# A graph layer on one core: every node's product with W1 made two batches before the end, with a plain node order

### Which function is being tuned?

```python
h = jnp.maximum(_layernorm(x, axis=-1), 0.0)
# _L0_gnn_ref(h, ...)
ea = edge_attr @ W_edge.T + b_edge
src, dst = (edge_index[0], edge_index[1])
msg = jax.nn.relu(x[src] + ea)            # x is h here
aggr = jax.ops.segment_sum(msg, dst, num_segments=N_NODES)
h = (1.0 + eps) * x + aggr
h = jax.nn.relu(h @ W1.T + b1)
return h @ W2.T + b2
# the layer's result is x + that
```

### What does the change do?

The last batches become two, of 18 and 12 tiles, in place of three. After the sums of batch 39 are in `acc`, PE multiplies all nodes by W1 (20 matmuls on two PSUM banks), and ACT copies the products to `z_all`, between its relus of the first and second side of batch 40. DVE begins the sums of batch 40 only when all is copied. The sums of the last two batches are copied from PSUM to `agg_sb`, multiplied by W1 on their own (`fold_ps`), and added to `z_all`. At the end ACT reads `z_all` and writes bias and relu back into `acc`, 625 nodes in one instruction, and PE multiplies by W2. Node order is plain, so a run of the reload and of the stores is one node of 384 bytes. At the start ACT normalises four chunks and DVE one, and the second ten of the first gathers wait for the statistics of the first thirty columns.

```diff
-LAST_SIDES = (8, 5, 2)
+LAST_SIDES = (9, 6)
+FOLDED = 2
 SLOTS = 2
 NODE_PARTS = 125
 NODE_RUN = 5
 LN_COLS = 10
 LN_PARTS = ((0, 10), (10, 30), (30, 50))
-ACT_CHUNKS = 3
+ACT_CHUNKS = 4
 RAW_PARTS = ((0, 10), (10, 20))
 BASE_COLS = 4
+FIRST_BURST = 10
 BOUND_ROWS = 96
 Z_SPLIT = 320
 BASE_FROM = 2
-HIDDEN_ONES_AT = 16
+ONES_AT = 16
...
+    FOLD = BATCHES - FOLDED
...
-        hidden = sb("hidden", [D + 1, N])
+        z_all = sb("z_all", [D, N + WINDOW])
+        agg_sb = sb("agg_sb", [D, SIDES * WINDOW])
...
-        acc = sb("acc", [D, N + WINDOW])
+        acc = sb("acc", [D + 1, N + WINDOW])
...
-        x_by_block = x.rearrange("(w p i) d -> p w (i d)", p=NP, i=RUN)
-        out_dram = out.rearrange("(w p i) d -> p w (i d)", p=NP, i=RUN)
+        x_by_block = x.rearrange("(w i p) d -> p w i d", p=NP, i=RUN)
+        out_dram = out.rearrange("(w i p) d -> p w i d", p=NP, i=RUN)
...
-        hidden_by_run = hidden[0:D, :].rearrange("f (w i p) -> f w p i", p=NP, i=RUN)
-        acc_nodes = acc[:, 0:N].rearrange("f (p j) -> f j p", p=NP)
+        x_rows = h_all[:].rearrange("p (w i d) -> p w i d", w=BLOCKS, i=RUN)
...
-        z_banks = [[agg_ps, prep_ps[0]], [prep_ps[1], const_ps]]
+        fold_ps = prep_ps[0][0:D, 0:SIDES * WINDOW]
...
-                sp.dma_start(x_blocks[a:b, :, :], x_by_block[a:b, :, :]).then_inc(x_again_in, 16)
+                sp.dma_start(x_rows[a:b, :, :, :], x_by_block[a:b, :, :, :]).then_inc(x_again_in, 16)
 
             for c in range(BLOCKS):
                 sp.wait_ge(result_done, c + 1)
                 for a, b in spread:
-                    sp.dma_start(out_dram[a:b, c, :], x_blocks[a:b, c, :]).then_inc(stored, 16)
+                    sp.dma_start(out_dram[a:b, c, :, :], x_rows[a:b, c, :, :]).then_inc(stored, 16)
...
             first = [(s, t) for s in range(SIDES) for t in range(side[0])]
-            for s, t in first:
+            for s, t in first[:FIRST_BURST]:
+                gather(x, 0, s, t)
+            pool.wait_ge(norm_ready, 2)
+            for s, t in first[FIRST_BURST:]:
                 gather(x, 0, s, t)
             pool.wait_ge(src_rest_in, 16)
...
-            normalise(2)
+            for c in range(2, ACT_CHUNKS):
+                normalise(c)
...
+            def copy_hidden_sums():
+                for k in range(BLOCKS * len(z_parts)):
+                    n0, n1 = z_parts[k % len(z_parts)]
+                    at = k // len(z_parts) * BLOCK
+                    act.wait_ge(z_done, k + 1)
+                    nc.scalar.copy(z_all[:, at + n0:at + n1],
+                                   prep_ps[k % len(z_parts)][0:D, 0:n1 - n0]).then_inc(z_copied, 1)
+
             for c in range(BATCHES):
                 for i, (s, t0, t1) in enumerate(halves[c]):
+                    if c == FOLD and i == len(halves[c]) // 2:
+                        copy_hidden_sums()
                     act.wait_ge(added, adds_to[c] + i + 1)
...
-            act.wait_ge(hidden_ones_set, 1)
             act.wait_ge(late_weights_in, 16 * N_LATE_WEIGHTS)
+            act.wait_ge(z_final, 1)
             for c in range(BLOCKS):
-                for i, (n0, n1) in enumerate(z_parts):
-                    act.wait_ge(z_done, len(z_parts) * c + i + 1)
-                    nc.scalar.activation(hidden_by_run[:, c, n0 // RUN:n1 // RUN, :],
-                                         z_banks[c % 2][i][0:D, 0:n1 - n0].rearrange("f (p i) -> f p i", i=RUN),
-                                         ACT.Relu, bias=b1_col[:, 0:1]).then_inc(mlp_relu_done, 1)
+                nodes = slice(c * BLOCK, (c + 1) * BLOCK)
+                nc.scalar.activation(acc[0:D, nodes], z_all[:, nodes], ACT.Relu,
+                                     bias=b1_col[:, 0:1]).then_inc(mlp_relu_done, 1)
...
-                pe.wait_ge(relu_done, adds_to[c + 1])
-                if c == LAST:
+                if c < LAST:
+                    pe.wait_ge(relu_done, adds_to[c + 1])
+                else:
                     pe.wait_ge(tail_relu_done, 1)
+                if c == FOLD:
+                    pe.wait_ge(z_copied, len(z_parts) * BLOCKS)
                 with pe.Fori(0, span + 1, WINDOW):
                     this_window = pe.snap(window)
                     pe.wait_ge(select_made, this_window)
...
                         tail = c == LAST and s == SIDES - 1
                         for t in range(side[c]):
                             tile = s * side[c] + t
+                            if c == LAST and (s, t) in half_at[c]:
+                                pe.wait_ge(relu_done, adds_to[c] + half_at[c][(s, t)] + 1)
                             mm = pe.matmul(agg_ps[0:D, s * WINDOW:(s + 1) * WINDOW], msg[c % 2][:, tile * D:(tile + 1) * D],
                                            select[:, tile, :], start=(t == 0), stop=(t == side[c] - 1 and not tail))
                         if tail:
...
                                            select[0:TAIL, tiles_of[c], :], start=False, stop=True)
                     mm.then_inc(agg_done, 1)
                     pe.reg_add(window, window, 1)
+                    if c >= FOLD:
+                        pe.wait_ge(agg_copied, pe.snap(folds))
+                        pe.matmul(fold_ps, w1[:], agg_sb[:], start=True, stop=True).then_inc(fold_done, 1)
+                        pe.reg_add(folds, folds, 1)
+
+            def all_hidden_sums():
+                pe.wait_ge(late_weights_in, 16 * N_LATE_WEIGHTS)
+                pe.wait_ge(acc_summed, pe.snap(window))
+                for k in range(BLOCKS * len(z_parts)):
+                    n0, n1 = z_parts[k % len(z_parts)]
+                    at = k // len(z_parts) * BLOCK
+                    if k >= len(z_parts):
+                        pe.wait_ge(z_copied, k - len(z_parts) + 1)
+                    pe.matmul(prep_ps[k % len(z_parts)][0:D, 0:n1 - n0], w1[:], acc[0:D, at + n0:at + n1],
+                              start=True, stop=True).then_inc(z_done, 1)
 
             for c in range(BATCHES):
                 if 0 <= c - BASE_FROM < BASES:
                     turn_base(c - BASE_FROM)
                 if c >= 1:
                     sum_windows(c - 1)
+                if c == FOLD:
+                    all_hidden_sums()
                 if c + 1 < BATCHES:
                     if c == 0:
                         pe.wait_ge(ones_set, 2)
                     edge_features(c + 1)
             sum_windows(LAST)
 
-            def hidden_sums(c):
-                if c >= 2:
-                    pe.wait_ge(mlp_relu_done, len(z_parts) * (c - 1))
-                for i, (n0, n1) in enumerate(z_parts):
-                    pe.matmul(z_banks[c % 2][i][0:D, 0:n1 - n0], w1[:], acc[:, c * BLOCK + n0:c * BLOCK + n1],
-                              start=True, stop=True).then_inc(z_done, 1)
-
-            pe.wait_ge(late_weights_in, 16 * N_LATE_WEIGHTS)
-            pe.wait_ge(base_put, BASES)
-            pe.wait_ge(acc_summed, pe.snap(window))
-            hidden_sums(0)
-            pe.wait_ge(select_made, pe.snap(window))
+            pe.wait_ge(acc_ones_set, 1)
             for c in range(BLOCKS):
-                if c + 1 < BLOCKS:
-                    hidden_sums(c + 1)
-                pe.wait_ge(mlp_relu_done, len(z_parts) * (c + 1))
+                pe.wait_ge(mlp_relu_done, c + 1)
                 if c >= 4:
                     pe.wait_ge(result_done, c - 3)
                 for i in range(RUN):
-                    mm = pe.matmul(edge_ps[c % 2][c // 2 % 2][0:NP, i * D:i * D + WINDOW], hidden[:, (c * RUN + i) * NP:(c * RUN + i + 1) * NP],
+                    n0 = (c * RUN + i) * NP
+                    mm = pe.matmul(edge_ps[c % 2][c // 2 % 2][0:NP, i * D:i * D + WINDOW], acc[:, n0:n0 + NP],
                                    w2[:], start=True, stop=True)
...
-            def add_sums(s, first, at):
+            def add_sums(s, first, at, total, sums):
...
+                folded = c >= FOLD
+                total, sums = (z_all, prep_ps[0]) if folded else (acc, agg_ps)
+
+                def add_side_0(done, this_window):
+                    if folded:
+                        dve.wait_ge(fold_done, dve.snap(folds))
+                        dve.reg_add(folds, folds, 1)
                     dve.wait_ge(acc_summed, this_window)
-                    add_sums(0, firsts[0], done).then_inc(side_summed, 1)
-                    if c == LAST:
-                        dve.wait_ge(side_summed, this_window)
-                        add_sums(1, firsts[1], done).then_inc(acc_summed, 1)
+                    add_sums(0, firsts[0], done, total, sums).then_inc(side_summed, 1)
+
+                def add_side_1(done, this_window):
+                    dve.wait_ge(side_summed, this_window)
+                    add_sums(1, firsts[1], done, total, sums).then_inc(acc_summed, 1)
+
+                def next_select(done, this_window):
                     dve.reg_mov(over, span - done - WINDOW)
```

(67 more changed lines are left out.)

### What did one profiled run look like?

The page is one execution under the profiler, slowest core; times in us unless marked ns, Lnnn a source line. Parts: engine busy times, 40 slices in busy tenths (PEclk is TensorE's granted clock), DMA queues, the critical chain, the costliest instruction groups (busy, mean ns, idle before and its releaser), DMA issues.

```text
span 1312.4 us, 10042 instructions
## 1 busy us (share of the span) xinstructions
PE 660.3 (50%) x3518; PEld 558.2 (43%) x3518; DVE 318.0 (24%) x535; ACT 125.6 (10%) x227; POOL 788.0 (60%) x838
## 2 busy tenths in 40 slices
PE   0335555555164555526454552565255555165668
PEld 0234544444063454415443452455154444154566
DVE  5902222222032222212111121122012111021242
ACT  4001000000000010000000010010000000000114
POOL 6566666666656566674666665566746666646530
PEclk9997766666566666756666665667556666566688
DMA  7513322222222233232222241233322222222242
GB/s 196 141 35 78 78 64 65 65 65 63 64 56 65 61 86 71 65 69 53 63 65 65 65 93 29 61 83 74 69 53 63 65 65 64 67 55 64 68 98 74
DMA packets 37037, 93.36 MB, mean 71 GB/s; under 512 B 15477, under 2 KB 17977, under 8 KB 33051
## 3 DMA queue, kind: packets, MB, share of 16 engines
q1 hardware_dynamic: 10395, 51.86, 15.6%
q0 software_dynamic: 26592, 40.85, 14.7%
HBM read 87.85 MB, written 4.80 MB: 71 GB/s over the span
## 4 chain that ended last, share of the span: by engine, by line
PE 46%; issue 45%; DVE 4%; another core or an unknown queue 3%; DVEq 1%; DMA 1%; SPq 0%; ACT 0%
PE agg_ps L403 28%; PE edge_ps L354 16%; PE edge_ps L441 1%; PE prep_ps L381 1%; DVE select L564 1%; DMA x_all<-x_dram 1%; PE prep_ps L426 0%; DVE acc L574 0%; DVE stats L479 0%; DVE gathered L532 0%; DVE h_all L509 0%; DVE acc L589 0%; DVEq L593 0%; PE agg_ps L426 0%
## 5 line engine op out<-in xcount | busy, mean ns | idle before, releaser
L271 POOL DMA_INDIRECT gathered<-h_table,src_all x810 | 767.1, 947 | 454.1 <-issue 235.3
L403 PE MATMUL agg_ps<-select,msg 128*96 128x128 f32 x1660 | 391.7, 363 | 511.5 <-issue 503.0
L403 PEld LDWEIGHTS agg_ps<-select,msg 128*96 128x96 f32 x1660 | 302.8, 226 | 598.4 <-issue 593.3
L354 PE MATMUL edge_ps<-w_edge,edge_in 97*128 97x96 f32 x1660 | 242.9, 308 | 79.7 <-issue 67.3
L354 PEld LDWEIGHTS edge_ps<-w_edge,edge_in 97*128 97x128 f32 x1660 | 232.9, 223 | 86.3 <-issue 86.1
L642 DVE TENSOR_TENSOR msg<-edge_ps,gathered 128x480 f32<-128x480 f32 x168 | 97.8, 645 | 677.9 <-remote 641.5
L329 ACT ACTIVATE msg<-msg 128x480 f32<-128x480 f32 x168 | 95.6, 600 | 1130.3 <-DVE msg L642 1087.5
L564 DVE TENSOR_TENSOR select<-const_ps,dst_rel 128x2560 f32<-128x2560 f32 (+3 forms) x44 | 120.4, 2737 | 7.1 <-issue 6.5
L603 DVE TENSOR_SCALAR dst_rel<-dst_rel 128x20 f32<-128x20 f32 (+3 forms) x43 | 8.5, 198 | 260.0 <-remote 156.2
L589 DVE TENSOR_TENSOR acc<-acc,agg_ps 96x128 f32 x86 | 24.0, 279 | 10.6 <-issue 9.9
L271 POOL DMA_INDIRECT gathered<-x_dram,src_all x20 | 19.1, 954 | 7.0 <-issue 5.8
(11 more groups left out here) (60 smaller groups left out, 90.3 us busy)
## 6 DMA issues: line engine op xcount, KB each, us to landing
edge_in<-edge_t_dram SPq DMA_DIRECT2D x40, 960.0 KB
gathered<-h_table,src_all POOLq DMA_INDIRECT x810
x_all<-x_dram SPq DMA_DIRECT2D x5, 420.0 KB
h_table<-h_all SPq DMA_DIRECT2D x5, 420.0 KB
h_all<-x_dram SPq DMA_DIRECT2D x1, 2100.0 KB
out_dram<-h_all SPq DMA_DIRECT2D x10, 210.0 KB
edge_in<-edge_t_dram SPq DMA_DIRECT2D x1, 768.0 KB
dst_by_row<-dst_rows_dram SPq DMA_DIRECT2D x1, 480.0 KB
```

What stands on the lines that cost most here:

```text
L271: nc.gpsimd.indirect_dma_start(out=gathered[c % SLOTS][:, at:at + D], out_offset=None, in_=table, in_offset=bass.IndirectOffsetOnAxis(ap=s ...
L354: mm = pe.matmul(edge_ps[s][t0 // HALF_TILES][:, (t - t0) * D:(t - t0 + 1) * D], edge_in[c % SLOTS][:, tile * EDGE_TILE:(tile + 1) * EDGE_ ...
L403: mm = pe.matmul(agg_ps[0:D, s * WINDOW:(s + 1) * WINDOW], msg[c % 2][:, tile * D:(tile + 1) * D], select[:, tile, :], start=(t == 0), sto ...
```

### How long did it take before?

| what | value |
|---|---|
| median of 3 runs | 1306.55 us (1305.86 to 1311.38) |
| the profiled execution | 1314.24 us, span 1312.4 us |
| PE busy (matmuls) | 660.3 us, 50% |
| POOL busy | 788.0 us, 60% |
| DVE busy | 318.0 us, 24% |
| ACT busy | 125.6 us, 10% |
| granted PE clock, mean of the span | 0.677 |
| granted PE clock, 100 to 600 us | 0.65 |
| granted PE clock, 1284 to 1290 us / 1290 to 1310 us | 0.50 / 0.99 |

### What was expected?

Gathers pace the unchanged long middle (0.95 us plus 0.29 us to issue the next). Closing begins 14 us later, W1's removal returns 10 to 11 us, stores may cost 1 us: +5 us, so 1311.5 us, range 1302 to 1322.

### Did it help?

The kernel now needs 0.53% more time.

| | median | lowest to highest |
|---|---|---|
| before, 35 runs | 1311.38 us | 1304.15 to 1320.63 us |
| after, 35 runs | 1320.47 us | 1305.91 to 1336.21 us |

The ratio of after to before is 1.0053, with a 95% interval of 1.0033 to 1.0073: about 7 us slower. This ratio leaves out runs more than 1.5% above the fastest run of the same kernel (9 of the 35 after, none before). The medians of all runs, in the table, lie 9.1 us apart.

The account below looks back on a forecast made before the run.

Parts of the forecast that it names:

- The way to 1299 us: At the end: products at PE's full pace, 11 us, with edge products and selects hidden beside them; faster 0.13 overall.
- The products, forecast at 14 us: After the last sum of batch 39: the products of all nodes lie on the path, 14 us.
- The 0.7 us per product: Early products: 0.54 us each at full clock, put at 0.7 us with ACT's copy between turns of two banks.
- What follows them up to the closing part: Behind the early products: edge product of batch 41, two sums and two foldings, an estimated 17 us.
- The closing part: Without W1 a block takes 1.09 to 1.2 us on PE instead of 2.15; 10 to 11 us back.
- The last gathers: Batches 40 and 41 gather two tiles more each: 5 us more ahead of batch 40's adds, less about 1 us.
- the 1 us that was taken off for a shorter landing: Ahead of the adds of batch 40: a shorter landing takes about 1 us off the 5 us of added gathers.
- The start: First 40 us: ACT, with one chunk more, ends at about 35.3 us; table ready 1.5 us sooner.
- the wait inside the first gathers: At the start: the later half of the first gathers is not held, as their condition comes as early as their turn.
- The small runs of 384 bytes: In the stores: smaller runs may cost 1 us.

### Why the sum of the prediction held, and which of its terms missed

The forecast was 1311.5 us from 1306.55 us, about 5 us slower. Measured were 0.53% (0.33% to 0.73%), about 7 us. The direction and the size came out, the size in part by luck: two terms of the sum missed, and their errors had opposite signs. The stretch between the early products and the closing part took 6 us more than forecast, and the start gained 4 us more. Two traces of the kernel after were taken, one with a span of 1316.4 us, which is meant where nothing else is said, and a longer one of 1334.3 us. The trace of the kernel before has 1312.4 us.

**The main cause of the loss is the early product with W1, which stands in the path instead of beside it.** With W1 at the end and all else of the change kept, the kernel took 0.9988 (0.9959 to 1.0018) of the time before, instead of 1.0053, and the time from the last sum of batch 39 to the end fell from 56.7 to 46.3 us, by 10.4 us. The two ratios come from different chips, but their intervals lie apart. With 18 of the 20 products left out and the foldings kept, that time fell by 10.6 us. PE, DVE and half of ACT's relus of batch 40 wait for the products, and the products wait for the last sum of batch 39, at 1259.7 us. The last gather was issued at 1249.2 us, so no wait for gathers is left there to fill. The forecast put the products on the path, and this step was right. The way to 1299 us that it held possible, products at 11 us with edge products and selects hidden beside them, did not come: the products took 15.1 us, and the edge product came behind them.

**The products, forecast at 14 us, took 15.1 us.** ACT's copies show their pace, and the last row (a group of the page: count, busy us and mean ns, idle us before and its main releaser) the weight loads of PE:

```profile
1261.41 0.42 ACT L342 COPY z_all<-prep_ps 96x320 f32<-96x320 f32 x1 [7.09 <-PE prep_ps L450]
1262.43 0.41 ACT L342 COPY z_all<-prep_ps 96x305 f32<-96x305 f32 x1 [0.59 <-PE prep_ps L450]
1263.49 0.42 ACT L342 COPY z_all<-prep_ps 96x320 f32<-96x320 f32 x1 [0.65 <-PE prep_ps L450]
...
1269.45 0.42 ACT L342 COPY z_all<-prep_ps 96x320 f32<-96x320 f32 x1 [0.23 <-PE prep_ps L450]
1270.07 0.41 ACT L342 COPY z_all<-prep_ps 96x305 f32<-96x305 f32 x1 [0.19 <-PE prep_ps L450]
```

```profile
L450 PEld LDWEIGHTS prep_ps<-acc,w 96*96 96x96 f32 x40 | 6.5, 191 | 12.3 <-ACT z_all L342 7.2
```

The first five come 1.0 to 1.1 us apart, those from the sixth on 0.56 to 0.72 us. The granted clock was 0.51 from 1260 to 1266 us and 1.00 from 1266 to 1275 us: PE, busy 4.8 of the ten microseconds before, began at 1.2 GHz and was granted 2.4 GHz while the products ran. The Trainium skill, in TensorE: Matmul & The Clock Gate, Part 1: The HAM clock gate, says that the slow clock is the default and that activity lifts it. By that rule the trace agrees: with 18 of the products left out, the same 24 edge records and 36 sum records behind them took 9.9 instead of 6.6 us. At full clock the pace of about 0.64 us is still more than the 0.54 us of a product in the closing part before: with two banks a product waits for the copy two before it, and the weight loads of PE stood 7.2 us in all behind ACT's copies. The 0.7 us per product of the forecast allowed for these turns but not for the slow start.

**What follows them up to the closing part was forecast at 17 us and took 23.1 us (1275.1 to 1298.2). This is the first step that missed.** The forecast gave one figure for the edge product, two sums and two foldings, without the order between them. Before, PE made the edge product of batch 41 while DVE made a `select`, so that it cost nothing; now it stands behind the products, 2.65 us. Each of the two last sums is followed by a copy to SBUF (0.43 us), a folding on PE (0.69 us) and two adds. In batch 40 DVE makes the next `select` ahead of these adds, which held them 1.5 us after the folding was done. Behind the very last adds DVE still builds a `select` for a batch that does not exist, and the memset that frees ACT stands behind it: 1.6 us in the chain, while before nothing waited for that `select`.

**The closing part was forecast to shrink by 10 to 11 us, and shrank by 9.9 us**, from 28.1 us (1284.3 to 1312.4) to 18.2 (1298.2 to 1316.4). From the second block on, DVE's adds of a block come 1.09 us apart, where they had come 2.15 us apart; the ten blocks took PE 13.2 us, as the first two still ran slower.

**The last gathers were forecast to come 4 us later against the adds of batch 38, and came 5.7 us later** (44.7 against 39.0 us). With the split changed alone they came 5.8 us later and the kernel took 1.0043 (1.0009 to 1.0077) of the time before. The mechanism was right: POOL issues two gathers more for each of batches 40 and 41 ahead of these adds, four of 1.25 us. The size was a little low, as the 1 us that was taken off for a shorter landing does not show. One batch less behind them gives back only 1.5 us.

**The start was forecast to gain 1.5 us, because ACT would end its chunks at 35.3 us, and the wait inside the first gathers was forecast to hold nothing. This is the second step that missed.** In the trace of 1316.4 us POOL paused 1.57 us after its tenth gather, the table was ready 5.5 us earlier (first gather from it at 35.16 against 40.71 us), and the adds of batch 1 came 5.7 us earlier. The chunk did not make this, but a wait that the forecast had taken for fixed: before, DVE stood 5.8 us idle behind its last statistics. In three of four traces with the new start POOL paused 1.25 to 1.57 us after its tenth gather, and DVE went on at once behind these statistics. In the fourth, the one of 1334.3 us, POOL's condition was met in time, POOL did not pause, and DVE stood 6.5 us, with the table at 42.7 us. That trace has the fourth chunk too, so the chunk alone does not free DVE, nor does it bring the gain of 1.5 us: ACT ended there at 35.8 us, 1.0 us ahead of DVE's last chunk before, but SyncE issues the stores of the table in order of the chunks, so those of the last two chunks followed each other from 35.83 us, the last at 37.5 us, against 37.2 us before. With the old start put back in the kernel after, DVE stood 6.7 us and the kernel took 1.0107 (1.0068 to 1.0146) of the time before. That the pause is what frees DVE is read from these traces and was not tried by itself. In the program, what stands between the last statistics and DVE's next instruction is DVE's wait for the semaphore that these statistics raise (`ordered`), so DVE waited for its own signal; why that came late stays open, and so does how often POOL pauses.

**The small runs of 384 bytes were forecast at up to 1 us, and cost nothing that the closing stretch shows**: 47.3 us with the plain order alone, 47.6 us before. The time of that kernel, 1.0021 (0.9983 to 1.0059), is too uncertain to say more. The queue that holds reload and stores has twice the packets and takes 15.7% of the DMA engines' time, against 15.6%; reload and stores are 4.8 of its 51.86 MB. The Trainium skill, in DMA: Bandwidth & Descriptors, Why small descriptors are slow (HBM only), gives a packet a fixed overhead of about 3 cycles beside one for each 32 bytes; by that page's figures an estimate is 15 cycles for 384 bytes and 63 for 1,920, so 19% more for the same bytes. These transfers lie beside work that takes longer, and no run here shows such a cost in the time.

The sum by the traces of 1312.4 and 1316.4 us: start -5.7, middle from the adds of batch 1 to those of batch 38 -4.5 (1119.3 to 1114.9, for which no part of the change is known to be the reason), split +5.7 ahead of the adds of batch 40, -0.6 up to the last sum of batch 39, and +9.1 to the end. That is +4.0 us. Without the middle it is +8.5 us, beside the 7 us that the ratio gives. In the last term the early products weigh +10.4 and the split -1.5.

### What carries over to other kernels?

Work that leaves the closing part is only won if it goes where an engine waits anyway. Here it went behind the last sum that it needed, ahead of the two batches that were left, and nearly all engines waited for it; look at which waits are left at the new place before counting what the old place gives back. When a stage is moved, write down the order of all that now follows it, with the waits: the edge product laid bare (2.65 us) and the useless `select` ahead of a signal (1.6 us) cost more than the error in the stage's own price (1.1 us). And an idle time in the trace that nobody explains is a term of the sum too: a change near it can take it away.

### What did the runs show that was not expected?

- The period of a batch is 29.4 us, but now and then two periods come as 15 to 28 and 34 to 49 us, their sum 61 to 68 us instead of 58.8. In the trace of 1316.4 us of the kernel after the adds came at 1084.41, 1106.02 and 1148.95 us, periods of 21.6 and 42.9 us. All kernels show this, and the four that ran on a slower chip, where the kernel before took 1328.7 us, show it more often: their middle was 1173 to 1181 us from the adds of batch 1 to those of batch 40, against 1158 to 1164 in the kernel before, the one with the split alone and the trace of 1316.4 us. Nothing in the change explains it, and it was not sought further.
- A short pause of POOL in its stream of gathers went together with 5.8 to 6.7 us less idle time on DVE behind its last statistics, while the DMA engines were full (share 1.03 to 1.07 from 12 to 20 us, with and without the pause). In the trace of 1316.4 us DVE stood 4.1 us later on, when its part of the table was done.
- SyncE took 11.42 us to issue the reload of x in runs of 384 bytes, and 1.07 us in runs of 1,920 bytes before. With the plain order alone it was 8.13 us. Nothing in the chain waited for it here.
